# Two of nine batches moved from the second to the late group of key units, and five late units moved to the middle of a step

## What was changed

The second group of units covers batches 2 to 6 instead of 2 to 8, so its products have 140 columns instead of 196, and its copies 560 elements for each partition instead of 784. The eight late units cover batches 7 to 15, with 252 columns and 504 elements instead of 196 and 392. Units 8, 10, 12, 14 and 15 are made in the middle of steps 2 to 6, in the score banks of the batch before; units 9, 11 and 13 at the end of steps 2 to 4, in the bank of the transposes. Scores of the step behind a middle unit wait for that unit's rest, and transposes of batches 2 to 4 for that of the unit at the end of the step.

```diff
--- before.py
+++ after.py
@@ -74,11 +74,13 @@
 PASSES = ((0, 0), (0, 1), (1, 0))
 
 
-UNITS = [(first, count, half, k, None) for first, count in ((0, 2), (2, 7)) for half in range(2) for k in range(2)]
+UNITS = [(first, count, half, k, None) for first, count in ((0, 2), (2, 5)) for half in range(2) for k in range(2)]
 UNIT_BANKS = (2, 6, 4, 0, 6, 4, 2, 6)
-LATE_UNITS, LATE_FROM = 8, 9
+LATE_UNITS, LATE_FROM = 8, 7
 UNITS += [(LATE_FROM, B - LATE_FROM, half, k, v) for half in range(2) for k in range(2) for v in range(2)]
-LATE_BANKS = (0,) + (4,) * (len(UNITS) - LATE_UNITS - 1)
+LATE_BANKS = (0, 4, 2, 4, 0, 4, 2, 0)
+MIDDLE = {2: 8, 3: 10, 4: 12, 5: 14, 6: 15}
+ENDING = {2: 9, 3: 11, 4: 13}
 
 
 def need(eng, sem, value):
@@ -602,12 +604,12 @@
             for s in range(2, B + 1):
                 if 1 <= s - 1 < B - 1:
                     context_rows_high(s - 1)
-                if 2 <= s - 1 < LATE_FROM:
-                    unit_high(LATE_UNITS + s - 2)
+                if s - 1 in ENDING:
+                    unit_high(ENDING[s - 1])
                 if s < B:
                     exp(s, 0)
-                if s == 2:
-                    unit_high(LATE_UNITS)
+                if s in MIDDLE:
+                    unit_high(MIDDLE[s])
                 if 0 <= s - 1 < B:
                     probs_high(s - 1)
                 if s < B:
@@ -786,8 +788,8 @@
                     row_max(s, 0)
                 if s < B:
                     row_max(s, 1)
-                if s == 2:
-                    unit_low(LATE_UNITS)
+                if s in MIDDLE:
+                    unit_low(MIDDLE[s])
                 if s + 2 < B:
                     context_high(s + 2)
                 if s == 2:
@@ -827,8 +829,8 @@
                 for k in range(IT):
                     if s >= 2:
                         sums_out(s - 2, k)
-                if 2 <= s < LATE_FROM:
-                    unit_low(LATE_UNITS + s - 1)
+                if s in ENDING:
+                    unit_low(ENDING[s])
             dve.wait_ge(rw_high, 1)
             dve.tensor_tensor(recip_parts[:, 1], recip_wide[:], recip_parts[:, 0], ALU.subtract).then_inc(rw_low, 1)
 
@@ -1011,10 +1013,8 @@
                     pe.wait_ge(qt_low, 4)
                 if b == 2:
                     pe.wait_ge(qt_low, 7 if half == 0 else 8)
-                if b == 3 and half == 0:
-                    pe.wait_ge(qt_low, LATE_UNITS + 1)
-                if b == LATE_FROM:
-                    pe.wait_ge(qt_low, LATE_UNITS + 4 * (half + 1))
+                if b - 1 in MIDDLE and half == 0:
+                    pe.wait_ge(qt_low, MIDDLE[b - 1] + 1)
                 if b >= 2:
                     pe.wait_ge(exp_done, 2 * (b - 2) + half + 1)
                 for n, (i, j) in enumerate(PASSES):
@@ -1031,8 +1031,8 @@
                 need(pe, pt_low, b)
                 if b == 0:
                     pe.wait_ge(qt_low, 6)
-                elif 2 <= b < LATE_FROM:
-                    pe.wait_ge(qt_low, LATE_UNITS + b)
+                elif b in ENDING:
+                    pe.wait_ge(qt_low, ENDING[b] + 1)
                 for half in range(2):
                     for c in range(CH):
                         last = pe.transpose(banks[:, 4 + half, c * ROWS:c * ROWS + ROWS],
@@ -1133,16 +1133,16 @@
                 if s < B:
                     scores(s, 0)
                     scores(s, 1)
-                if s == 2:
-                    pe.wait_ge(exp_done, 4)
-                    key_rows(LATE_UNITS)
+                if s in MIDDLE:
+                    pe.wait_ge(exp_done, 2 * s)
+                    key_rows(MIDDLE[s])
                 if s - 1 < B:
                     probs_transpose(s - 1)
                 if 0 <= s - 2 < B:
                     weigh_context(s - 2)
-                if 2 <= s < LATE_FROM:
+                if s in ENDING:
                     pe.wait_ge(pt_low, s)
-                    key_rows(LATE_UNITS + s - 1)
+                    key_rows(ENDING[s])
 
             def head_outputs(v, k):
                 for p in range(2):
```

## The program it belongs to

```python
q = layernorm(x) @ w_q + b_q                       # 16 x 112 x 256
k, v = split(ctx @ w_kv + b_kv)                    # ctx: 16 x 375 x 256
x = x + softmax(q @ k.T * SCALE) @ v @ w_out + b_out
h = layernorm(x)
g = mean(relu(h @ gW1.T + gb1) @ gW2.T + gb2)      # 8 gates for each of the token slots
y = relu(h @ mix(g, eW1).T + mix(g, eb1))
x = x + y @ mix(g, eW2).T + mix(g, eb2)
```

## Baseline

| what | value |
|---|---|
| time, median of 3 runs | 201.3 us (200.69 to 201.76) |
| the profiled execution: its own time | 201.64 us |
| the profiled execution: span on the slowest core | 199.9 us |
| spans of the eight cores, 0 to 7 | 199.0, 199.2, 198.0, 199.9, 198.7, 199.8, 199.9, 198.5 us |
| granted TensorE clock of the eight cores, 0 to 7 | 0.997, 0.997, 1.0, 0.991, 1.0, 0.991, 0.991, 0.999 |
| TensorE busy | 191.5 us (96%) |
| VectorE, ScalarE, GpSimd busy | 125.3, 98.6, 117.5 us |

### One profiled run, no edit

The page is one execution under the profiler, slowest core; times in us unless marked ns, Lnnn a source line. Parts: engine busy times, 40 slices in busy tenths (PEclk is TensorE's granted clock), DMA queues, the critical chain, the costliest instruction groups (busy, mean ns, idle before and its releaser), DMA issues.

```text
span 199.9 us, 3791 instructions; the slowest of 8 cores (198.0 to 199.9 us)
## 1 busy us (share of the span) xinstructions
PE 191.5 (96%) x1490; PEld 178.9 (89%) x1490; DVE 125.3 (63%) x231; ACT 98.6 (49%) x176; POOL 117.5 (59%) x76
## 2 busy tenths in 40 slices
PE   6799799999999999999999999999999999999994
PEld 6686679998887999999868999999999999999993
DVE  1667867786787899976819499908104454352723
ACT  2256755666555675866772145636443534444200
POOL 4067547776878877864790469978494444444400
PEclk9999789999999999999999999999999999999999
DMA  7824654979699889960045200573977486763001
GB/s 124 260 83 154 159 152 89 266 151 218 190 214 273 224 196 277 282 189 3 0 153 168 71 34 3 157 211 105 327 214 239 136 246 191 198 201 98 0 3 46
DMA packets 13234, 31.52 MB, mean 158 GB/s; under 512 B 1616, under 2 KB 6448, under 8 KB 13216
## 3 DMA queue, kind: packets, MB, share of 16 engines
q1 hardware_dynamic: 13216, 31.27, 56.6%
HBM read 31.04 MB, written 0.23 MB: 156 GB/s over the span
## 4 chain that ended last, share of the span: by engine, by line
PE 82%; DMA 6%; DVE 6%; issue 2%; ACT 2%; POOL 1%; ACTq 0%
PE banks L303 40%; PE banks L1024 15%; PE banks L288 6%; DMA ct_raw<-in_ctx_t 4%; PE banks L1038 4%; PE banks L291 3%; PE banks L1091 3%; PE banks L1197 3%; DMA x_sb<-in_x 2%; PE banks L1152 1%; PE banks L1177 1%; PE banks L1187 1%; POOL ct_parts L479 1%; PE banks L1084 1%; DVE recip_parts L833 1%
## 5 line engine op out<-in xcount | busy, mean ns | idle before, releaser
L523 POOL TENSOR_TENSOR w_parts<-raw,w_parts 128x1024 fp32r<-128x1024 f32 x20 | 48.7, 2445 | 32.3 <-ACT w_parts L566 27.2
L566 ACT ACTIVATE w_parts<-raw 128x1024 fp32r<-128x1024 f32 x30 | 31.7, 1058 | 31.7 <-PE banks L303 30.0
L303 PE MATMUL banks<-ht_parts,w_parts 128*128 128x224 f32 x384 | 43.0, 275 | 0.0
L303 PEld LDWEIGHTS banks<-ht_parts,w_parts 128*128 128x128 f32 x384 | 43.0, 192 | 0.0
L479 POOL TENSOR_TENSOR ct_parts<-ct_raw,ct_parts 128x752 fp32r<-128x752 f32 x15 | 27.2, 1810 | 20.6 <-DVE ct_parts L724 14.0
L303 PE MATMUL banks<-gated_parts,w_parts 128*128 128x224 f32 x336 | 38.2, 276 | 0.0
L303 PEld LDWEIGHTS banks<-gated_parts,w_parts 128*128 128x128 f32 x336 | 37.8, 192 | 0.1
L1024 PE MATMUL banks<-ct_parts,qt_parts 128*112 128x376 f32 x180 | 34.2, 338 | 0.3 <-DVE qt_parts L746 0.2
L484 POOL TENSOR_TENSOR cn_parts<-cn_raw,cn_parts 128x768 fp32r<-128x768 f32 x15 | 27.6, 1841 | 9.0 <-ACT cn_parts L535 9.0
L1024 PEld LDWEIGHTS banks<-ct_parts,qt_parts 128*112 128x112 f32 x180 | 30.1, 174 | 2.7 <-issue 0.9
L288 PE MATMUL banks<-pt_parts,cn_parts 128*128 128x448 f32 (+1 forms) x90 | 30.5, 386 | 0.0
(11 more groups left out here) (120 smaller groups left out, 206.9 us busy)
## 6 DMA issues: line engine op xcount, KB each, us to landing
raw<-in_w SPq DMA_DIRECT2D x30, 512.0 KB, 4.3
cn_raw<-in_ctx_n SPq DMA_DIRECT2D x15, 384.0 KB, 5.2
ct_raw<-in_ctx_t SPq DMA_DIRECT2D x15, 375.0 KB, 5.2
z_raw<-in_w SPq DMA_DIRECT2D x2, 512.0 KB, 6.6
cn_last_raw<-in_ctx_n SPq DMA_DIRECT2D x1, 384.0 KB, 5.4
ct_third_raw<-in_ctx_t SPq DMA_DIRECT2D x1, 375.0 KB, 7.8
wq_raw<-in_wq SPq DMA_DIRECT2D x1, 256.0 KB, 3.4
wk_raw<-in_wkt SPq DMA_DIRECT2D x1, 256.0 KB, 5.6
```

Source lines behind the costliest of these rows:

```text
L303: mm = pe.matmul(out_ap, left(a), right(b), start=first and n == 0, stop=last and n == len(PASSES) - 1, skip_group_check=True)
L523: pool.tensor_tensor(w_parts[:, slot(n), 1], raw[:, slot(n)], w_parts[:, slot(n), 0], ALU.subtract)\
L566: act.activation(w_parts[:, slot(n), 0], raw[:, slot(n)], ACT.Copy).then_inc(w_high, 1)
```

## Expected

The prediction took TensorE to bound the attention from the scores of batch 2 on. Its terms summed as 201.3 - 0.5 - 1.2 = 199.6 us (200.8 if the clock falls as before); it predicted 199.7 us, range 198.8 to 201.4.

## Timing with the edit

Run time went up by 1.2%.

The changed kernel takes 203.66 us (median), the kernel before 201.22 us in the same comparison: a ratio of 1.0118, with a 95% interval from 1.0092 to 1.0143. The forecast was 199.7 us.

The account below looks back on a forecast made before the run.

Parts of the forecast that it names:

- moving the units into the middle of a step costs no new wait on TensorE: Middle of a step: today's rest ended at 28.03 us, the scores needing it started at 30.10, so no new TensorE wait.
- Its way to a slower kernel: Five middle units hold VectorE, some 0.3 us each reaching TensorE, and the clock still falls: 202.3 us; slower by over 0.5%: 0.11.
- The clock behind the early idle time: At the scores of batch 2: idle time falls from 1.24 to about 0.7 us, clock likelier than not stays up, 1.2 us gained.
- the 0.3 us of new waiting: Second half of the scores of batch 2 meets the rest of unit 7: estimated 0.3 us of new waiting.
- The columns: Chain ahead of the scores of batch 2, at 140 of 196 columns: these scores start about 1.27 us earlier.
- 0.77 was forecast: Late units: 56 more columns cost 24 ns per matmul record, over 32 records 0.77 us at the full clock.
- gaining 0.5: Net gain of 0.5 us from the earlier start of the scores of batch 2, after the late units pay for it.

## Looking back

### Why the prediction was wrong

The change made the kernel slower because it brought a tiny VectorE instruction, a scaling of two numbers for each partition (column sums of the output weights), into the middle of a run of long GpSimd instructions. There it took 4.80 instead of 0.15 us on six of eight cores (the stop, below), and TensorE waited 2.4 us for VectorE's work behind it. With this scaling and its like neighbour moved to ScalarE, the changed kernel took 201.37 instead of 203.66 us, the time of the kernel before (201.49 us beside it). With both left on VectorE and the GpSimd instruction that runs beside them, the addition of the output bias, cut to 8 of 256 columns, it took 201.01 us, and the scaling 0.15 to 0.18. On four of the cores GpSimd ran without a gap there too, so the unbroken run is not the whole condition; what else decides stays open.

**The step that failed: that moving the units into the middle of a step costs no new wait on TensorE.** The prediction looked at the moved units' own copies and rests and at the scores that wait for them. There it was right: on the two cores without the stop TensorE waited in all for 0.3 us between 26 and 90 us, where an undisturbed core before waited for 0.2. Its way to a slower kernel, middle units that delay VectorE by 0.3 us each, did not come about either. What it put at nothing, without a reason, is what the units leave behind in the steps that they left. Before, each of steps 7 and 8 ended with a late unit (a product of the queries with the key weights for the later batches), and VectorE's subtraction for its rounding rest came ahead of the next row maxima; in step 9 of core 3 the last row maximum was done at 65.16 us, 1.05 us after GpSimd had begun the addition of the output bias (64.11 us). With the units gone from those steps it was done at 63.14 us on core 7, 0.18 us before that addition began (63.32 us). So the context copy that GpSimd's next instruction needs was ready early, GpSimd ran three instructions without a gap, and the scaling behind the copy was shut out until the third ended. With the new places alone, and the old sizes, five of eight cores showed the stop and the kernel took 204.63 us; that the empty steps 7 and 8 are what does it is read from these times, and no run puts a unit back there.

The Trainium skill, "SBUF — State Buffer", section "Who interferes with whom", says that VectorE's copies and scalings can need a port pair that GpSimd uses too, and that whoever issues first keeps it for the whole instruction while the other is blocked. The traces agree that the scaling is shut out. Reductions and a subtraction that read PSUM are not: with the scalings on ScalarE they took 1.15 us (two reductions) and 0.86 us beside the same run of GpSimd. The measurement differs in length, and it decides: the scaling waited through three GpSimd instructions (4.80 us), and not only for the one that was running.

**The price of the wait.** From the start of the scores of batch 2 to that of the last batch's weighted context, two cores of the changed kernel without the stop took 72.97 and 73.00 us. Core 6, with the stop and the clock at 1.00, took 75.91 us, and the five cores whose clock fell behind the stop took 76.88 to 77.04. So the stop cost 2.9 us, 2.4 of them in TensorE's one wait for the work behind the scaling, and the clock up to 1.1 more. The clock had stood at 1.00 and fell to 0.50 after TensorE's 2.38 us of idle time.

**The clock behind the early idle time: right where it acts, but it buys less than forecast.** The prediction held that a shorter idle time of TensorE ahead of the scores of batch 2 keeps its clock up, worth 1.2 us. The idle time fell from 1.24 to 0.82 us and the clock stayed up there on all eight cores of the profiled execution of the changed kernel; before, it fell on three. Over the profiled executions of all six kernels measured here it fell behind 1.24 us on 5 of 24 cores, and behind 0.82 us on none of 24. A core of the kernel before on which it fell took 73.90 to 74.08 us for the stretch above, an undisturbed one 72.6, so a fall costs 1.4 us, near the 1.2 forecast; the 0.3 us of new waiting that the forecast took off is not there (these scores took 2.32 us). But the time is that of the slowest of eight cores. With the scalings on ScalarE only 5 of 80 spans had a mean clock under 0.995 (before: 42 of 184; with the old groups in the new places, and the scalings on ScalarE: 22 of 72), and the mean span fell from 198.72 to 198.23 us, yet the slowest core of each run only from 199.76 to 199.56 us, in the mean. Among cores whose clock did not fall the slowest is at 199.02 us before and 199.14 then: with the scalings on ScalarE the spans of such cores lie 1.8 us apart within one run, in the mean, by their starts and small waits, more than a fall costs. The prediction subtracted one core's gain from the time of the slowest of eight.

**The columns: mis-sized at both ends.** The start of the scores of batch 2, counted from the first product of the queries, moved from 13.26 to 12.46 us: 0.80 us, where 1.27 was forecast. A pair of units took 1.16 us (forecast 0.96), the copy 0.64 (0.59) and the rest 0.74 (0.69). Scaling a duration by its columns left out the part that does not shrink: 29% fewer columns took 13% off the pair, 22% off the copy and 24% off the rest. With the units in their new places and the scalings on ScalarE, new group sizes against old, the stretch above grew from 71.95 to 72.87 us on undisturbed cores: 0.9 us, where 0.77 was forecast. So the smaller second group loses 0.1 us on an undisturbed core instead of gaining 0.5, and the two times agree (201.37 and 201.36 us).

**What was not foreseen in the other direction.** On undisturbed cores the new places, with the scalings on ScalarE and the old groups, shorten that stretch from 72.6 to 71.95 us. Together with the smaller second group that is a gain of 0.55 us on such a core, which hardly shows in the slowest of eight.

### What to carry to other kernels

When work leaves a step, look at what then runs side by side there, above all at VectorE copies and scalings against long GpSimd instructions that follow each other without a gap, and not only at the waits of the work that moved. An instruction that takes 0.15 us in one gap took 4.80 us when the gap closed; put such small operations on ScalarE, or where GpSimd waits anyway. A gain on some cores is worth to the time of the slowest core only what the next slowest core leaves of it.

### What the runs showed of the hardware that was not expected

A VectorE scaling of 2 elements for each partition, issued while a GpSimd instruction ran, did not get in at the next change of GpSimd's instructions, nor at the one behind it: 4.80 to 4.82 us on six cores, always to the end of GpSimd's run. Behind an addition cut to 16 elements for each partition (0.53 us) it did get in, at 0.18 us, though GpSimd went on without a gap. A context copy issued in the same way did get in at such a change (63.05 us on core 7, done in 0.72 us, with GpSimd's next instruction at 1.60 us, where it took 1.28 in the kernel before). What decides this stays open.

TensorE's clock stayed at 1.00 on five of eight cores behind an idle time of 1.24 us in the kernel before, on all eight behind the same idle time with the old groups in the new places and the scalings on ScalarE, and on one of six behind 2.4 us in the changed kernel: the same idle time does not always bring the fall.
